# A four-layer vision tower: single tiles a quarter turn apart in place of pairs half a turn apart

### Which function is being tuned?

```python
h = tokens(x)                                                   # patches @ W + b, class token, positions
h = h + L0_attn(layernorm(h)); h = h + L0_ffn(layernorm(h))     # Sinkhorn attention; 8 experts, top 2, one shared
h = h + L1_attn(layernorm(h)); h = h + L1_ffn(layernorm(h))     # attention of width 768; a block with its own attention, 8 experts, top 2
h = h + L2_attn(layernorm(h)); h = h + L2_ffn(layernorm(h))     # attention mixed with position scores; 16 experts, top 4
h = h + L3_attn(layernorm(h)); h = h + L3_ffn(layernorm(h))     # decayed linear attention, SiLU block; 8 experts, top 2

# in L0_attn, per head, C = 1 - cosine of the tokens, 1000 on the diagonal:
log_K = -C / 0.1
for _ in range(10):
    log_u = log_marg - logsumexp(log_K + log_v[..., None, :], axis=-1)
    log_v = log_marg - logsumexp(log_K + log_u[..., :, None], axis=-2)
z = exp(log_u[..., :, None] + log_K + log_v[..., None, :])
```

### Which lines change?

One tile is now a unit by itself (SIZE = 1), and the chain is cut in four stages by CUTS. While one tile is in the last quarter, the next one is in the third, and so on. ORDER lists all steps of a layer in one order, four quarters merged; every engine issues its steps in it. The gathers for the next turn keep their place in the chain under a name of their own. The semaphores' targets are written so that they hold for the tiles that are a turn behind. Calls on all engines change alike:

```diff
-LENGTH = {"wide_q": 10, "wq_cp": 5, "wide_k": 10, "wk_cp": 6, "wide_v": 10, "wv_cp": 4, "S": 13, "sm_scale": 2,
...
-    spans = [(second, S[cut], S["end"]), (first, 0, S[cut])]
-    places = [place(*span) for span in spans]
-    while places[0] is not None or places[1] is not None:
-        n = 0 if places[1] is None or (places[0] is not None and places[0] <= places[1]) else 1
-        places[n] = place(*spans[n])
-
-
-def two_at_once(eng, turn, S, cut, done):
-
-    ahead = {c: done[c] for c in range(WAYS // 2)}
-    behind = {c: done[c] for c in range(WAYS // 2, WAYS)}
-    run(turn(0, ahead, 0))
-    with eng.Fori(0, NT // WAYS) as i:
-        side_by_side(S, cut, turn(i, ahead, 1), turn(i, behind, 0))
-        side_by_side(S, cut, turn(i, behind, 1), turn(i + 1, ahead, 0))
-    run(turn(NT // WAYS, ahead, 1))
...
+SIZE = 1
+CUTS = {0: ('l1', 'u6', 'v'), 1: ('a.sm_scale', 'a.o_cp', 'sm_sub'), 2: ('S', 'm_sum', 'n1_aggr'), 3: ('e_max', 'av', 'ff1')}
+ORDER = {
+    0:
+        "v sm_exp u6 l1 embed w6 e1 k2 m6 s2 hcur sm_sum vb n0_stats l6 u2 n0_aggr w2 e6 sm_inv n0_log pn n0_rstd k7 n0_norm "
...
+    3:
+        "ff1 av e_max y0 y1 q_tr y2 y3 kx q_dg n0_stats n0_aggr n0_log n0_rstd p_sig n0_norm p_one r1_sq p_inv r1_log p_amp "
+        "p_ph r1_rstd p_abs d_s gather r1_norm p_cos d_m f1_tr ff_s d_r p_mul p_tmp d_f ff_m f1_cp o p_sig2 p_one2 ff2 r2_sq "
+        "lat p_inv2 p_lin r2_log p_clip p_dec r2_rstd lat_act v_x r2_norm big S fo_tr h4 h_st fo_cp n4_stats big_cp n4_aggr "
+        "proj n4_log n4_rstd qk_sq n4_norm P_m f4_tr qk_ss px f4_cp og gt qk_log ao qk_rs g_cp x2 ge_top qk_n pt ge_keys h3 "
...
+def steps_done(i, c, N, k):
+
+    if isinstance(i, int) or c == 0:
+        return i * N + k
+    return (i + c) * N - (c * N - k)
+
+
+def staged(eng, turn, S, layer, done):
+
+    ways = WAYS // SIZE
+    units = NT // SIZE
+    place = {name: n for n, name in enumerate(ORDER[layer].split())}
+    edges = [0] + [S[cut] for cut in CUTS[layer]] + [S["end"]]
+
+    def part(i, unit, stage):
+        live = {}
+        for step in chain(turn(i, live, 0), turn(i, live, 1)):
+            live.clear()
+            if edges[stage] <= S[step] < edges[stage + 1]:
+                live.update({c: done[c] for c in range(unit * SIZE, unit * SIZE + SIZE)})
+                yield place[step]
+
+    def merge(parts):
+        heads = [[next(p, None), p] for p in parts]
+        while any(h[0] is not None for h in heads):
+            head = min((h for h in heads if h[0] is not None), key=lambda h: h[0])
+            head[0] = next(head[1], None)
+
+    def block(first, past):
+        parts = []
+        for stage in reversed(range(ways)):
+            unit = past - stage
+            if isinstance(first, int) and not 0 <= first * ways + unit < units:
+                continue
+            turns, unit = divmod(unit, ways)
+            parts.append(part(first + turns if turns else first, unit, stage))
+        merge(parts)
+
+    loops = (units + 1 - 2 * ways) // ways + 1
+    for past in range(ways - 1):
+        block(0, past)
+    with eng.Fori(0, loops) as i:
+        for past in range(ways - 1, 2 * ways - 1):
+            block(i, past)
+    for past in range(ways - 1, units + ways - 1 - ways * loops):
+        block(loops, past)
...
-                        pe.wait_ge(done[c], i * N + (S[step] + 1))
+                        pe.wait_ge(done[c], steps_done(i, c, N, S[step] + 1))
...
-                two_at_once(pe, turn, S, "d_s", done)
+                staged(pe, turn, S, 3, done)
```

More of the change, by code:

```diff
@@ L9 @@
+from itertools import chain
 from contextlib import ExitStack
@@ new lines @@
+ORDER = {
[5 rows of a table added]
+        "gg_top gg_keys u5 gg_repl w5 l0 T1 gg_mask e0 g_pen rm g_sm m5 ge_top k1 rmu ge_keys rm_tr ge_repl s1 ge_mask im pos "
[6 rows of a table added]
+        "f4_cp gt g_cp S ge_top wk_cp ge_keys ge_repl ge_mask pos g_sub a.S val kp g_exp count sm_scale d_top g_w a.o gather "
+        "g_sum eq ix v sm_max g_rc g_n kw a.o_tr wm ws gi keep ",
+    2:
+        "n1_aggr m_sum S y0 n1_log y1 n1_rstd m_inv n1_norm pn n0_stats h3 n0_aggr pt r1_sq h_st n0_log r1_log n0_rstd sm_max "
+        "gather pc1 pc0 n0_norm r1_rstd r1_norm f0_tr av sm_sub f1_tr f0_cp f1_cp v sm_exp qkT xr gt oc1 oc0 g_cp ge_top proj "
+        "ge_keys ge_repl ge_mask pos g_sub sm_sum vb val g_exp count d_top g_w kx q_dg g_sum eq ix sm_inv mix_f g_rc mix_a g_n "
+        "wm h1 ws mix_b keep n1_stats ",
+    3:
[3 more added lines that the diff above has]
+        "proj n4_log n4_rstd qk_sq n4_norm P_m f4_tr qk_ss px f4_cp og gt qk_log ao qk_rs g_cp x2 ge_top qk_n pt ge_keys h3 "
+        "ge_repl qk_w ge_mask r3_sq pos g_sub r_cos r_sin r3_log val g_exp count r3_rstd pc1 pc0 d_top g_w r3_norm g_sum eq ix "
+        "r_add pt2 f3_tr g_rc g_n e_min wm f3_cp pc2 e_exp ws keep ",
+}
@@ L771, in go @@
                     def go(c, step, passed=None):
[L772 to L775, removed]
+                        dve.wait_ge(done[c], steps_done(i, c, N, S[step] + 1))
                         if passed is not None:
@@ L964, in turn @@
                     yield from sinkhorn(0, SINK_CUT)
-                two_at_once(dve, turn, S, f"k{SINK_CUT}", done)
+                staged(dve, turn, S, 0, done)
             @block.scalar
@@ L972, in go @@
                     def go(c, step):
-                        act.wait_ge(done[c], i * N + (S[step] + 1))
+                        act.wait_ge(done[c], steps_done(i, c, N, S[step] + 1))
                     def tile_of(c):
@@ L1032, in turn @@
                     yield from sinkhorn(0, SINK_CUT)
-                two_at_once(act, turn, S, f"k{SINK_CUT}", done)
+                staged(act, turn, S, 0, done)
             @block.gpsimd
@@ L1039, in go @@
                     def go(c, step):
-                        pool.wait_ge(done[c], i * N + (S[step] + 1))
+                        pool.wait_ge(done[c], steps_done(i, c, N, S[step] + 1))
                     def tile_of(c):
@@ L1086, in _ @@
                 first_sent_pool(pool, done, B, ident, sent)
-                two_at_once(pool, turn, S, f"k{SINK_CUT}", done)
+                staged(pool, turn, S, 0, done)
             @block.tensor
@@ L1136, in turn @@
                     yield from sinkhorn(0, SINK_CUT)
-                two_at_once(pe, turn, S, f"k{SINK_CUT}", done)
+                staged(pe, turn, S, 0, done)
 def turn_tensor_named(pe, go, done, step, src, ps, bank, ident):
@@ L2199, in layer1_tokens @@
               ln_steps("n2") + ln_steps("n3") + turn_steps("f3") + "qkT|xr q_dg|kx S sm_scale sm_max|v sm_sub|vb sm_exp sm_sum sm_inv " + TRIPLES + "proj x2 h3 h_st|" + ln_steps("n4") + turn_steps("f4") + "gt " + ROUTER_SENT + "kw wm ws gi keep")
-    N = S["end"]
+    N, S["gather"] = S["end"], S["a.o"]
     done = {c: sem(f"l1_tile{c}_steps") for c in range(WAYS)}
@@ L2260, in go @@
                     def go(c, step, passed=None):
-                        dve.wait_ge(done[c], i * N + (S[step] + 1))
+                        dve.wait_ge(done[c], steps_done(i, c, N, S[step] + 1))
                         if passed is not None:
@@ L2325, in turn @@
                         yield from router_vector(dve, go, done, B, ps, E, 2, None, sending=True, limit=K["l1_limit"])
-                two_at_once(dve, turn, S, "a.o", done)
+                staged(dve, turn, S, 1, done)
             @block.scalar
@@ L2376, in turn @@
                         yield from router_scalar(act, go, done, B, E)
-                two_at_once(act, turn, S, "a.o", done)
+                staged(act, turn, S, 1, done)
             @block.gpsimd
@@ L2389, in go_past @@
                     def go_past(c, step):
-                        pool.wait_ge(done[c], i * N + (S[step] + 2))
+                        pool.wait_ge(done[c], steps_done(i, c, N, S[step] + 2))
                     def tile_of(c):
@@ L2394, in turn @@
                     if half == 1:
-                        yield from gather_next(pool, go_past, done, B, i, "a.o", "ys", 2, y_rows, sent_rows, sent_weights,
+                        yield from gather_next(pool, go_past, done, B, i, "gather", "ys", 2, y_rows, sent_rows, sent_weights,
                                                index_ready, got)
@@ L2405, in _ @@
                 gather_pool(pool, done, B, 0, lambda c: c, 2, y_rows, sent_rows, sent_weights, index_ready, got)
-                two_at_once(pool, turn, S, "a.o", done)
+                staged(pool, turn, S, 1, done)
                 for c in done:
@@ L2478, in turn @@
                         yield from place_tensor(pe, go, done, B, ps, WAYS * i, counted, K["before"], ones, sent_count, E)
-                two_at_once(pe, turn, S, "a.o", done)
+                staged(pe, turn, S, 1, done)
 def qk_tensor(pe, go, done, ps, xT, w):
@@ L2501, in layer2_tokens @@
               "h3 h_st|" + rms_steps("r1") + turn_steps("f1") + "gt " + ROUTER_SENT.replace("|kp", "") + "wm ws keep")
-    N = S["end"]
```

(21 more changed lines are left out.)

4 lines of the change are left out of this document (removed), and 9 rows, old and new, of the table ORDER.

### What did one profiled run look like?

The page is one execution under the profiler, slowest core; times in us unless marked ns, Lnnn a source line. Parts: engine busy times, 40 slices in busy tenths (PEclk is TensorE's granted clock), DMA queues, the critical chain, the costliest instruction groups (busy, mean ns, idle before and its releaser), DMA issues. The chain is left out here.

```text
span 4646.3 us, 60369 instructions
## 1 busy us (share of the span) xinstructions
PE 3328.7 (72%) x19444; PEld 2844.7 (61%) x19444; DVE 2455.8 (53%) x6995; ACT 1524.4 (33%) x3890; POOL 1012.0 (22%) x1324
## 2 busy tenths in 40 slices
PE   4666666665585999999686778758946666766792
PEld 2444444443585888888586666648846666656792
DVE  3555455554473555555453554537854544453683
ACT  2333332332361332323232222215643333333450
POOL 1222223222001121221101333430032232321005
PEclk7666666665795988989687666669976665565896
DMA  5040413000440000000121000005520000000552
GB/s 207 5 152 5 186 39 122 11 5 5 116 151 21 9 17 10 15 15 7 50 73 44 16 21 18 20 20 169 163 76 13 10 18 9 18 13 8 157 180 70
DMA packets 188003, 262.85 MB, mean 57 GB/s; under 512 B 63041, under 2 KB 140927, under 8 KB 187650
## 3 DMA queue, kind: packets, MB, share of 16 engines
q1 hardware_dynamic: 128866, 220.54, 14.8%
q0 software_dynamic: 58880, 39.22, 3.7%
HBM read 140.04 MB, written 118.77 MB: 56 GB/s over the span
## 5 line engine op out<-in xcount | busy, mean ns | idle before, releaser
L1102 PE MATMUL L0ps<-L0t_kv,c_bmask 111*111 111x444 f32 x440 | 317.2, 867 | 187.2 <-POOL L0t_kv L1049 187.0
L1049 POOL TENSOR_TENSOR L0t_kv<-L0t_P,L0t_small 111x444 f32<-111x444 f32 x220 | 207.0, 964 | 671.5 <-DVE L0t_small L801 671.3
L1102 PEld LDWEIGHTS L0ps<-L0t_kv,c_bmask 111*111 111x111 f32 x440 | 106.0, 267 | 315.0 <-POOL L0t_kv L1049 245.2
L791 DVE TENSOR_TENSOR L0t_kv<-L0t_P,L0t_vb 111x444 f32<-111x444 f32 x198 | 114.0, 617 | 330.9 <-ACT L0t_vb L987 312.5
L982 ACT ACTIVATE L0t_vb<-L0ps 111x444 f32<-111x444 f32 x220 | 118.1, 542 | 450.0 <-PE L0ps L1102 448.8
L3154 PE MATMUL L3ps<-L3t_xT,c_l_w 96*128 96x111 f32 x704 | 144.7, 404 | 4.0 <-ACT L3t_xT L231 4.0
L3154 PEld LDWEIGHTS L3ps<-L3t_xT,c_l_w 96*128 96x128 f32 x704 | 141.8, 314 | 7.5 <-ACT L3t_xT L231 7.5
L2163 POOL DMA_INDIRECT L3t_yk<-y_rows,L3t_ixg x96 | 133.5, 1390 | 33.1 <-issue 33.1
L216 PE MATMUL L3ps<-c_ident,L3t_V 111*96 111x111 f32 x132 | 29.0, 382 | 150.7 <-DVE L3t_V L207 150.6
L2149 POOL DMA_INDIRECT x_rows<-L2t_xs,L2t_ixc x88 | 122.7, 1394 | 33.7 <-issue 32.1
L667 POOL COPY h_all<-L1t_hcur 111x192 f32 (+1 forms) x22 | 7.0, 341 | 561.9 <-DVE L1t_hcur L1989 561.9
(11 more groups left out here) (764 smaller groups left out, 10697.4 us busy)
## 6 DMA issues: line engine op xcount, KB each, us to landing
x_rows<-zero SPq DMA_DIRECT2D x18, 1920.0 KB
y_rows<-zero SPq DMA_DIRECT2D x18, 1920.0 KB
l3b_raw<-in_l_w SPq DMA_DIRECT2D x52, 576.0 KB
l2b_raw<-in_l_w SPq DMA_DIRECT2D x52, 432.0 KB
l0b_raw<-in_l_w SPq DMA_DIRECT2D x36, 360.0 KB
l2b_rows_in<-x_rows SPq DMA_DIRECT2D x52, 192.0 KB
y_rows<-l2b_rows_out SPq DMA_DIRECT2D x52, 192.0 KB, 2.0
cap_raw<-in_l_w SPq DMA_DIRECT2D x16, 576.0 KB, 7.3
```

The lines of the kernel that those rows point to most:

```text
L791: dve.tensor_tensor(B[c]["kv"][:, :, :], B[c]["P"][:, :, :], B[c]["vb"][:, :, :], ALU.mult).then_inc(done[c], 1)
L1049: pool.tensor_tensor(B[c]["kv"][:, :, :], B[c]["P"][:, :, :], over(B[c]["small"][:, 6, :].unsqueeze(2), [T, H, NTOK]), ALU.mult).then_inc( ...
L1102: pe.matmul(ps[c][0:T, 1, 0:H * NTOK], K["bmask"][:, :], B[c]["kv"][:, :, :].rearrange("p h m -> p (h m)"), start=True, stop=True).then_in ...
```

### What were the times without the change?

| | |
|---|---|
| time, median of 3 runs | 4665.7 us (4646.35 to 4665.8) |
| the profiled execution's own time | 4648.13 us |
| its span | 4646.3 us |
| TensorE busy | 3328.7 us (72%) |
| its weight loads | 2844.7 us (61%) |
| VectorE busy | 2455.8 us (53%) |
| ScalarE busy | 1524.4 us (33%) |
| GpSimd busy | 1012.0 us (22%) |
| mean granted TensorE clock | 0.729 |

### What was expected?

The prediction took the order of waits, with no engine full in the middle of layer 0's token stage, as the bound. Savings of 190, 30, 40 and 80 us for layers 0 to 3 made 4665 - 340 = 4325 us, range 4110 to 4560.

### What happened to the run time?

The kernel now needs 4.9% more time.

The kernel became slower: 4886.1 us (median of 4 runs, 4862.9 to 4926.7) against 4665.8 us; the ratio is 1.0488, with a 95% interval of 1.0414 to 1.0561. The profiled execution took 4867.1 us, its span is 4865.3 us against 4646.3.

The account below looks back on a forecast made before the run.

Parts of the forecast that it names:

- Layer 1 has TensorE busy 645 of 696 us, so only about 30 us.: Layer 1's token stage, middle part: TensorE is busy 645 of 696 us, so single tiles save only about 30 us.
- Layer 0 turns out a tile every 53 us; I expect some 44, over 22 tiles about 190 us less.: Layer 0's token stage: a tile every 53 us, TensorE busy 34 of them; some 44 expected, about 190 us less.
- a round's chain: Layer 0's token stage: one Sinkhorn round's waits over VectorE, GpSimd, TensorE and ScalarE, 4.4 us a tile, ten rounds per tile.
- Layer 2: about 40 us less.: Layer 2's token stage: TensorE is busy 358 of 464 us, so about 40 us less.
- Layer 3 would give 100; its table loads double, so I take 20 back: 80 less.: Layer 3's token stage: 100 us gain, less 20 for table loads going from 66 to about 132; 80 us less.
- The strongest way to a slower kernel: Fixed engine order blocks other tiles, no wait shrinks, layer 3's 85 us of loads count: 4750 us; slower by over 0.5%: 0.10.

### Why was the prediction wrong?

**The main cause.** The change made the kernel 219 us slower because, in layer 1's token stage, TensorE's mean granted clock fell from 0.83 to 0.66, and with it the stage grew from 877 to 1105 us. The same matmuls in the same order took 33.5 us a tile while the clock was at its full 2.4 GHz and 53.0 us once it lay mostly at 1.2 GHz. With layer 1 alone put back in pairs the kernel took 4657.7 us, the time of before. With everything as changed and three useless matmuls per tile put into gaps where TensorE waited 0.7 to 0.9 us, the clock rose to 0.90, TensorE's busy time in the stage fell from 973 to 754 us, and the kernel took 4630.3 us, 256 us less than without them. One such matmul per tile, in the gap in which the clock was seen to fall, took the kernel to 4667.9 us; all three in a place without gaps took it to only 4805.4 us. That the clock is the cause is shown by these runs. Whether it falls there for the waits or for the narrow matmuls around them is open, as the added matmuls change both.

**"Layer 1 has TensorE busy 645 of 696 us, so only about 30 us."** This is the step that failed. It took busy time as an amount of work that an interleaving can only pack more tightly. Busy time grows when the clock falls, and the clock depended on the interleaving. The bound did hold at the full clock: 33.5 us a tile against 36.0 in the middle of the stage before. But the new order puts a stretch of transposes, 24 matmuls of 37 columns and two short waits for ScalarE's copies once into each single tile's turn; there the clock fell, and it stayed low for the following 41 to 48 us although TensorE was busy for 97 to 98% of them; it came back just behind matmuls of 192 columns or while those of 384 columns ran. In the kernel with pairs the clock was low for only 17 us of every 72, two tiles' time. The forecast was -30, the stage made +228.

**"Layer 0 turns out a tile every 53 us; I expect some 44, over 22 tiles about 190 us less."** The mechanism was right, the size too large. By the starts of the tiles' first products in the traces, the steady pace went from about 51 us a tile to about 45. Over 22 tiles that pace gives some 145 us, and the stage gave 122, as its start and end, which the 53 us had in them, grew by some 23. VectorE's wait for the exponential fell from 238 to 59 us for the same 164 steps. One reading in the chain was off: TensorE's product of a Sinkhorn round was counted with 0.858 us, the mean of one record, but the trace has two records per product (369 for 184 products), together 1.4 us, so that a round's chain is 4.9 us and not 4.4; the sum did not use it.

**"Layer 2: about 40 us less."** It took 37 us more, at 0.63 in place of 0.65 of the clock, idle rather than busy (TensorE idle 208 us against 177, busy 443 against 437). The steady pace itself became slower, 27.3 us a tile in place of 25.5, which over 22 tiles is about the whole loss. No run took this stage apart; which step of the new order causes it stays open.

**"Layer 3 would give 100; its table loads double, so I take 20 back: 80 less."** The stage took 78 us more. The loads did double, 69 to 135, but with 38 of them taken away it stayed at 958 us: TensorE's idle time fell by 40 us and its busy time rose by 41 us, at a clock of 0.58 in place of 0.62, so what the loads cost by themselves is not shown; as a way to shorten the stage they failed. The 100 us of gain, taken from idle time alone, were the error. TensorE's order begins each turn with a feed-forward product (ff1) and an attention product (av) of two tiles, 11.7 us together, ahead of one microsecond of transposes (q_tr) for which a third tile waits, and ScalarE stood still for 11.5 us, VectorE for 9.2. With the transposes put first the stage went from 957 to 899 us. That is 58 of its 78 us; some 20 us stay unexplained.

**The strongest way to a slower kernel**, 4750 us, had the mechanism of layer 3 (one fixed order, one late step blocks the other tiles) but priced it by the table loads alone, and gave the clock no term. The measured 4886 us lie outside the range of 4110 to 4560 us. One sign stood in the rows: in layer 1's middle part the clock was 0.89 and not 1.00 with TensorE busy for 93% of the time, so a TensorE as busy as that did not hold it up throughout.

### What carries over to other kernels?

Where TensorE is almost always busy, read the granted clock beside the busy share, and look at the places where it falls: here a finer interleaving of several chains put narrow matmuls and short waits into every tile's turn, and the clock that was lost there cost more than the interleaving gained. With 38 table loads fewer, too, 40 us less of waiting came with 41 us more of busy time, and the stage stayed as long. So compare TensorE's busy time with the same matmuls before and after, not its idle time alone.

Give each stage of a kernel its own verdict before merging a schedule for all of them: here one stage gained 122 us and another lost 228 by the same idea. And in a fixed order across in-order engines, put the short step that others wait for ahead of the long ones (58 us here).

### What did the runs show of the hardware?

Extra work on the engine that bounds a stage made the stage shorter: 22 matmuls of 384 columns in one gap of 0.86 us per tile took layer 1's stage from 1105 to 907 us. Three such matmuls per tile in a dense place took the stage to 1020 us, a third of the way that the same three in the gaps took it (856 us).

The instructions alone do not fix the clock's course. Layer 1's stage, with the same instructions, took 1105, 1069 and 1135 us in the traces of three kernels that do not differ in it (the changed one, the one with fewer table loads and the one with the transposes first), with mean clocks of 0.66, 0.69 and 0.64. The slow pace of 53 us a tile can last for many tiles: in the first trace no stretch at the full clock was longer than 10 us from 448 us into the stage to its end, in the third from 101 us to 781 us. The changed kernel's four runs spread over 64 us, with the mean clock over the whole kernel at 0.699 in the two short ones and 0.692 and 0.687 in the two long ones; the ten with all three gaps filled spread over 15.

A table load takes 1.28 us here, and nothing beside it shows: ScalarE was idle for 2.4 us in all before the 135 loads of the changed kernel. In its timeline of layer 3, the load begins as the work before it ends, and the work behind it as the load ends:

```profile
4013.95 0.88 ACT L3053 COPY L3t_big<-L3ps 111x408 f32<-111x408 f32 x2
4014.85 1.28 ACT L3031 ACT_TABLE_LOAD   x1
4016.14 0.29 ACT L221 ACTIVATE L3t_rstd<-L3t_mv,eps 111x1 f32<-111x1 f32 x1
```

The Trainium skill, "ScalarE: Activation LUTs", section "What ACT_TABLE_LOAD costs", gives about 1283 ns for the load, which agrees, and about as much again for a drain, which does not show in these rows.
